# Dense blocks four slices ahead, and the first 1000 nodes' chunks before the last four, in a two-layer graph kernel

### What is the reference?

```python
h = maximum(layernorm(x), 0)
for layer in (1, 2):                       # own weights each
    msg = concat([h[src], edge_attr], -1) @ W_msg.T
    agg = segment_sum(msg, dst, N)
    gi, gh = agg @ Wih.T + bih, h @ Whh.T + bhh
    r = sigmoid(gi_r + gh_r); z = sigmoid(gi_z + gh_z)
    n = tanh(gi_n + r * gh_n)
    h = (1 - z) * n + z * h
out = x + h
```

### Which lines change?

Before a layer's loop, the first four slices of its first dense block run. In the loop, groups 1 to 9 go with a block's last three slices, group 10 with its sums' addition, and groups 13 to 24 with the next block's first four slices; in the last iteration groups 13 to 24 have no dense work. Chunks come in the order 4 to 45, 0 to 3, 46 to 49, and chunks 0 to 3 count as ready after the 12th group of the last iteration. In the first layer, ten dense attribute groups instead of six precede the loop, and the last iteration has four instead of eight. The preparation has five short operations more on VectorE, one iota, one memset and one select more on GpSimd. The diff, cut to its core:

```diff
-USED = 3 * SLICES
+LEAD = 4
+PLACED = 3 * (SLICES - LEAD)
+NEXT_AT = SLOTS - 3 * LEAD
+AFTER = 4
+DENSE_SUB = 2
+LATE_ATTR = (3, 7, 11, 13)
...
-    HEAD = DENSE - ITERS * ATTR
+    HEAD = DENSE - (ITERS - 1) * ATTR - len(LATE_ATTR)
+    DENSE_STEP = (ITERS - 1) * SUBS + DENSE_SUB
...
-        def order(layer):
+        def order(layer, last=False):
             if layer:
                 return [(q, q, None) for q in range(SLOTS)]
-            return [(q, None, q // AR) if q % AR == AR - 1 else (q, q - q // AR, None) for q in range(SLOTS + ATTR)]
+            at = LATE_ATTR if last else tuple(range(AR - 1, SLOTS + ATTR, AR))
+            found, gi, ai = [], 0, 0
+            for q in range(SLOTS + len(at)):
+                if q in at:
+                    found.append((q, None, ai))
+                    ai += 1
+                else:
+                    found.append((q, gi, None))
+                    gi += 1
+            return found
         def place(layer, it, q):
             return it * len(order(layer)) + q + (0 if layer else HEAD)
-        def place_in(layer, gi):
-            return gi if layer else gi + gi // (AR - 1)
+        def place_in(layer, gi, last=False):
+            return [q for q, g, ai in order(layer, last) if g == gi][0]
+        def dense_unit(gi, more):
+            if gi is None:
+                return None
+            if gi < PLACED:
+                return 0, LEAD + gi // 3, gi % 3
+            if gi >= NEXT_AT and more:
+                return 1, (gi - NEXT_AT) // 3, gi % 3
+            return None
...
         def chunk_at(i):
+            at = i + ROT - (CHUNKS - AFTER) * ((i + ROT + AFTER + 64 - CHUNKS) >> 6) + (CHUNKS - AFTER - ROT) * (
+                (i + AFTER + 64 - CHUNKS) >> 6) - CHUNKS * ((i + 64 - CHUNKS) >> 6)
             if isinstance(i, int):
-                return (i + ROT) % CHUNKS
-            c = i + ROT - CHUNKS * ((i + ROT + 64 - CHUNKS) >> 6)
...
-            nc.gpsimd.memset(gidx[:, 0:DENSE], float(STEPS))
+            nc.gpsimd.memset(gidx[:, 0:DENSE], float(DENSE_STEP))
...
             nc.gpsimd.affine_select(out=late[:, :], in_=late[:, :], compare_op=ALU.is_ge, fill=0.0,
-                                    base=-(CHUNKS - ROT - 1), pattern=[[0, 1]], channel_multiplier=1)
+                                    base=-(CHUNKS - 1), pattern=[[0, 1]], channel_multiplier=1)
+            nc.gpsimd.affine_select(out=dense_on[:, :], in_=dense_on[:, :], compare_op=ALU.is_ge, fill=0.0,
+                                    base=-(CHUNKS - AFTER - ROT), pattern=[[0, 1]], channel_multiplier=1)
...
-                def chunk(i, groups_done, blocks_done, packs_done):
+                def chunk(i, groups_done, blocks_done):
...
                     nc.tensor.matmul(ps_nh, wT[:, layer, 7, :], h_ch[:, :], start=True, stop=True)
-                    pe.wait_ge(pack_kept, packs_done + 2)
                     nc.tensor.matmul(ps_r, wT[:, layer, 5, :], h_ch[:, :], start=True, stop=False)
...
                 if layer == 0:
                     for p in range(HEAD):
                         attr_group(p, p % AR, p // AR)
-                with pe.Fori(0, ITERS) as it:
+                for sl in range(LEAD):
+                    for k in range(PACKS):
+                        pack(block_of(layer, 0), sl, k)
+                    slice_multiply(block_of(layer, 0), sl)
+                def iteration(it, more):
                     blk = block_of(layer, it)
-                    for q, gi, ai in order(layer):
+                    places = order(layer, not more)
+                    for q, gi, ai in places:
                         attr_n = attr_use(it, q)
                         if gi is None:
                             attr_group(place(layer, it, q), slot(layer, q), attr_n)
                         else:
                             group(place(layer, it, q), slot(layer, q), gi % RING, P,
                                   attr_n, gather_use(layer, it, gi))
-                            sl, phase = divmod(gi, 3)
-                            if gi >= USED:
-                                if gi == USED:
-                                    window_of_block(blk)
-                            elif phase < 2:
-                                pack(blk, sl, 2 * phase)
-                                pack(blk, sl, 2 * phase + 1)
+                        unit = dense_unit(gi, more)
+                        if gi == PLACED:
+                            window_of_block(blk)
+                        elif unit is not None:
+                            ahead, sl, phase = unit
+                            if phase < 2:
+                                pack(blk + ahead, sl, 2 * phase)
+                                pack(blk + ahead, sl, 2 * phase + 1)
                             else:
-                                slice_multiply(blk, sl)
-                        last = q + 1 == len(order(layer))
+                                slice_multiply(blk + ahead, sl)
+                        last = q + 1 == len(places)
                         if last or (gi is not None and gi % RING == RING - 1 and gi + 1 < SLOTS):
                             u = SUBS - 1 if last else gi // RING
                             ready_chunks(pe, it * SUBS + u,
-                                         lambda i: chunk(i, place(layer, it, q + 1) + layer * ORDERED[0], blk + last,
-                                                         blk * (SLICES * PACKS) + min((u + 1) * 2, SLICES) * PACKS))
+                                         lambda i: chunk(i, place(layer, it, q + 1) + layer * ORDERED[0],
+                                                         blk + (u + 1 >= DENSE_SUB)))
+                with pe.Fori(0, ITERS - 1) as it:
+                    iteration(it, True)
+                iteration(ITERS - 1, False)
                 group(TAIL[layer], TAIL[layer] % AR, 0, REST, TAIL[layer] // AR, gather_use(layer, ITERS, 0))
                 overflow(pe, over_body)
-                last_chunks(pe, lambda i: chunk(i, ORDERED[0] + layer * ORDERED[1], (layer + 1) * ITERS,
-                                                (layer + 1) * (ITERS * SLICES * PACKS)))
+                last_chunks(pe, lambda i: chunk(i, ORDERED[0] + layer * ORDERED[1], (layer + 1) * ITERS))
...
+            nc.vector.scalar_tensor_tensor(out=low_touch[:, :], in0=base_all[:, :], scalar=float(ROT * CHUNK),
+                                           in1=gidx[:, :], op0=ALU.is_lt, op1=ALU.mult)
...
+            nc.vector.tensor_reduce(dense_need[:, :], low_touch[:, :], AX.X, ALU.max)
...
+            nc.vector.tensor_tensor(dense_need[:, :], dense_need[:, :], dense_on[:, :], ALU.mult)
             chained(nc.vector.tensor_tensor(need[:, :], need[:, :], late[:, :], ALU.max))
+            chained(nc.vector.tensor_tensor(need[:, :], need[:, :], dense_need[:, :], ALU.max))
...
+                def head_slices():
+                    for sl in range(LEAD):
+                        for k in range(2, PACKS):
+                            if sl == 0:
+                                lo_pack(0, k)
+                            pack_of(block_of(layer, 0), sl, k)
+                        for k in range(2):
+                            pack_of(block_of(layer, 0), sl + 1, k)
...
                     for k in range(2):
                         lo_pack(0, k)
                         pack_of(0, 0, k)
+                    head_slices()
...
                         onehot_of(q, gathered(0, q), slot(1, q), dst_use(1, 0, q))
+                    head_slices()
                     dve.wait_ge(agg_cleared, CHUNKS)
...
+                        add_window(place(layer, it, q), g, slot(layer, q), P, gi is not None)
+                        onehot_after(it, q, places, more)
+                        if gi == PLACED:
                             add_block(it, blk, place(layer, it, q + 1))
...
+                for sl in range(LEAD):
+                    for k in range(PACKS):
+                        pack(block_of(layer, 0), sl, k)
                 if layer == 1:
                     for k in range(SUBS):
                         act.wait_ge(hr_loaded[k], 16 * len(PARTS))
                 keep_rows(0)
...
```

More of the change, by code:

```diff
@@ L66, in build @@
     assert FULL == DENSE + STEPS * RING and 0 < REST < P and E == FULL * GROUP + REST * TILES
+    assert NEXT_AT % 3 == 0 and PLACED < DENSE_SUB * RING <= NEXT_AT
     assert N == CHUNKS * CHUNK and H == P and sum(X_LOADS) == LN_STEPS and CHUNKS < 64
@@ L196, in build @@
         late = start_only(P, 1)
+        cend_own = start_only(P, 1)
+        dense_on = start_only(P, 1)
+        dense_need = start_only(P, 1)
         need = start_only(P, 1)
@@ L221, in build @@
         spans = start_only(P, NSTAT)
+        low_touch = start_only(P, NSTAT)
         over = start_only(VC, 2)
@@ L427, in chunk_at @@
         def chunk_at(i):
+            at = i + ROT - (CHUNKS - AFTER) * ((i + ROT + AFTER + 64 - CHUNKS) >> 6) + (CHUNKS - AFTER - ROT) * (
```

(99 more changed lines are left out.)

### What does the profiler show before the change?

One profiled execution on the slowest core, in us unless ns is written; L12 is line 12 of the kernel. 1 busy time (PEld: TensorE's weight loads), 2 busy tenths in 40 slices (PEclk: granted clock), 3 DMA queues, 4 the chain that ended last, 5 costly groups with the idle time before them and its releaser, 6 DMA issues.

```text
span 3196.4 us, 74048 instructions
## 1 busy us (share of the span) xinstructions
PE 2436.1 (76%) x20375; PEld 2156.7 (67%) x20376; DVE 1526.9 (48%) x4894; ACT 727.8 (23%) x2049; POOL 2321.4 (73%) x2386
## 2 busy tenths in 40 slices
PE   1888878788888889898847667677767777777777
PEld 1777767777777777787737666566666666666665
DVE  7644444544555554555524343443434444444544
ACT  6211212122222222232221112112212122222222
POOL 3777777777777777777537777777777777777772
PEclk9978888889889898898878778778878788787787
DMA  7333333333333333333252222222222222222221
GB/s 200 95 87 89 91 87 89 91 88 91 91 92 89 89 96 91 87 96 85 74 115 54 55 57 59 55 58 59 61 57 59 61 62 62 61 61 61 64 63 40
DMA packets 352773, 249.44 MB, mean 78 GB/s; under 512 B 226511, under 2 KB 314839, under 8 KB 352479
## 3 DMA queue, kind: packets, MB, share of 16 engines
q0 software_dynamic: 74496, 152.46, 18.8%
q1 hardware_dynamic: 255117, 70.98, 10.7%
q10 hardware_dynamic: 22866, 22.53, 2.4%
HBM read 226.51 MB, written 19.20 MB: 77 GB/s over the span
## 4 chain that ended last, share of the span: by engine, by line
POOL 45%; PE 23%; issue 18%; DVE 5%; DMA 2%; DVEq 2%; ACT 2%; ACTq 1%; POOLq 1%; SPq 1%
POOL rows L667 45%; PE ps_v L768 6%; PE ps_win L808 5%; PE ps_win L792 3%; DVEq L1191 1%; PE ps_d L872 1%; PE ps_b L886 1%; PE ps_b L885 1%; PE ps_d L901 1%; DMA rows<-h_table,idx 1%; DMA rows<-x_table,idx 1%; PE ps_a L892 1%; ACT hr L1377 1%; DVEq L1221 1%; PE ps_c L894 1%
## 5 line engine op out<-in xcount | busy, mean ns | idle before, releaser
L667 POOL DMA_INDIRECT rows<-x_table,idx x1156 | 1147.6, 993 | 408.9 <-issue 346.9
L667 POOL DMA_INDIRECT rows<-h_table,idx x1156 | 1149.6, 994 | 402.2 <-issue 348.9
L808 PE MATMUL ps_win<-onehot,rows 128*128 128x80 f32 x4624 | 750.3, 314 | 395.3 <-DMA rows<-x_table,idx 291.4
L808 PEld LDWEIGHTS ps_win<-onehot,rows 128*128 128x128 f32 x4624 | 667.4, 222 | 454.9 <-issue 229.6
L768 PE MATMUL ps_v<-hr,a_blk 125*128 125x128 f32 x4800 | 702.8, 315 | 0.0
L768 PEld LDWEIGHTS ps_v<-hr,a_blk 125*128 125x128 f32 x4800 | 686.1, 231 | 0.0
L1119 DVE SCALAR_TENSOR_TENSOR v_hot<-v_cur,lane 128x42 bf16<-128x42 f32 (+13 forms) x1180 | 435.9, 425 | 187.6 <-PE ps_q L761 175.9
L1403 ACT COPY a_blk<-ps_q 125x224 f32<-125x224 f32 (+5 forms) x504 | 223.6, 480 | 1202.5 <-PE ps_q L761 1121.8
L792 PE MATMUL ps_win<-onehot,attr 128*64 128x80 f32 x3128 | 311.5, 252 | 121.0 <-DVE onehot L1134 81.6
L792 PEld LDWEIGHTS ps_win<-onehot,attr 128*64 128x64 f32 x3128 | 258.2, 148 | 164.5 <-DVE onehot L1134 89.3
L1134 DVE TENSOR_TENSOR onehot<-lane,rel 128x320 f32<-128x320 f32 x682 | 338.6, 496 | 23.4
(11 more groups left out here) (189 smaller groups left out, 1758.6 us busy)
## 6 DMA issues: line engine op xcount, KB each, us to landing
attr<-in_edge_attr_dram SPq DMA_DIRECT2D x390, 128.0 KB
rows<-h_table,idx POOLq DMA_INDIRECT x1156
rows<-x_table,idx POOLq DMA_INDIRECT x1156
dst_in<-in_dst_dram SPq DMA_DIRECT2D x678, 2.0 KB
idx<-in_src_dram SPq DMA_DIRECT2D x576, 2.0 KB
x_table<-out_sb ACTq DMA_DIRECT2D x50, 125.0 KB
attr<-in_x_dram ACTq DMA_DIRECT2D x50, 125.0 KB
out_dram<-out_sb ACTq DMA_DIRECT2D x50, 125.0 KB
```

Source lines behind the costliest of these rows:

```text
L667: nc.gpsimd.indirect_dma_start(out=rows[0:parts, s, j, :], out_offset=None, in_=table[:, :], in_offset=bass.IndirectOffsetOnAxis(ap=idx[0: ...
L808: mm = nc.tensor.matmul(ps_win[r % 2][:, 0:WIN], rows[0:parts, rr, j, :], onehot[0:parts, r % 2, j, :], start=(j == 0), stop=(j == TILES - 1))
```

### How fast was the old version?

| what | value |
|---|---|
| time, median of 3 runs | 3199.79 us (3197.8 to 3202.44) |
| profiled execution's own time | 3198.12 us |
| span of its trace | 3196.4 us |
| GpSimd busy | 2321.4 us (73%) |
| TensorE busy | 2436.1 us (76%) |
| VectorE / ScalarE busy | 1526.9 / 727.8 us |
| gathers, x1156 in each layer | 993 and 994 ns each |
| chain that ended last, by engine | POOL 45%, PE 23%, issue 18%, DVE 5% |

### What did the forecast say?

The prediction took GpSimd's gathers to set the pace, the time being their stream plus each layer's head and tail. Its terms, -54 + 39 + 8 + 12 = +5 us, gave about 3204 us, range 3188 to 3217.

### Did it help?

Run time went up by 1.4%.

The changed kernel took 3248.18 us (median of 4 runs, 3247.03 to 3249.53) against 3201.11 us of the kernel before beside it: ratio 1.0145, 95% interval 1.0129 to 1.0161. The profiled execution took 3247.03 us, its span is 3245.2 us, 48.8 us more than before.

A forecast was written before the change was run, and what follows sets the result against it.

The forecast's parts named there:

- slower: The whole kernel: the side on which the changed kernel takes longer than the kernel before, chance 0.42.
- Tails: Each layer's end: four of five node chunks after the last group move ahead, giving back about 54 us over both layers.
- The last iterations' gathers: Each layer's last iteration: the prediction gave no term for these gathers going faster or slower by themselves.
- First layer's head: First layer's start: first sum, behind four more attribute groups and four slices, comes at about 142; gathers stand some 39 us.
- Second layer's head: Second layer's start: the slices wait for the first half of the node rows, an estimated 8 us.
- Five chunks in a row: After group 12 of each layer's last iteration: four moved chunks join one due there, costing 6 us per layer, 12.
- the ring of gathered groups: At the five chunks of each last iteration: gathers already made cover some 27 of the chunks' about 31 us.
- Nothing between head and tail: Iterations between each layer's head and its last iteration: the prediction gave no term, so no change there.

### Why the prediction missed

The prediction had the side right, slower, and took 3204 us, +5, in a range of 3188 to 3217; measured were 3248 us. The main cause of the loss is that GpSimd's gathers, which set the pace, came to stand for TensorE: at the layers' heads (41.7 + 9.0 us), behind the five chunks of each last iteration (31.5 us) and in the first layer's iterations 8 to 11 (40.7 us), 123 us in all. The shorter tails gave back 57 us and the last iterations' gathers, with less dense work beside them, 14 us. Most of what was not foreseen is the 40.7 us, and 28.3 of these come from a longer formula for a chunk's number. Step by step:

- **Tails, -54 predicted.** Four of the five chunks at each layer's end move ahead. From a layer's last gather to the next layer's first, and to the end, it took 57.8 and 58.0 us before, 28.7 and 29.9 in the changed kernel: -57. The term was right, its parts less so: with the old chunk order put back and the dense lead kept these were still 51.6 and 51.7 us, so the moved chunks gave 45 us, where 50 were meant, and the lead 12, where 4 were meant for the blocks' sums. That the sum came so close is luck.
- **The last iterations' gathers, left out of the sum.** Without the standing behind the chunks, the last iteration's 96 gathers, up to the start of the next one, took 123.2 us in the first layer (134.9 before) and 122.6 in the second (124.5 before), 14 us less. With the old chunk order and the lead kept they took 123.2 and 122.8, so this comes with the lead and not with the chunks. The likely reason, not tried by itself, is that half of these groups have no dense work any more.
- **First layer's head, 39 predicted.** The seventh group's gather waits for the first sum, which now follows four slices: 41.7 us. Leaving most of TensorE's part of these slices out cut the standing to 30.8 us and the first iteration from 166.1 to 155.6 us in the trace, so the term counts in full.
- **Second layer's head, 8 predicted.** 9.0 us.
- **Five chunks in a row, 12 predicted.** Measured were 14.7 and 16.8 us, 31.5 in all. The step that failed here is that the ring of gathered groups would cover 27 of the 31 us. In the first layer the chunks ran the 31 us foreseen, from 1599.3 to 1630.4 us, but GpSimd stood from 1618.3 on, 19 us after they began: TensorE had summed group 12 then, and GpSimd was already in group 15. In the second layer the ring covered 24 us, but the chunks ran 39 us, from 3140.3 to 3179.5, the first of them with a wait of 4.8 us for the block's sums. With the old chunk order this standing was gone, so it is the chunks'.
- **Nothing between head and tail.** This is the step that failed most: the sum was made of heads, tails and the last iterations, and held the stream of gathers unbroken elsewhere. The first layer's iterations 8 to 11 lost 40.7 us. There TensorE has hardly any slack: over these four iterations it waited 11.3 us for rows in the kernel before, and not at all in the changed one, where it is the limit. The new order of chunks needs a longer formula for a chunk's number, three shifted terms instead of one, computed on TensorE and on ScalarE in every chunk; the prediction put these lines of the diff at nothing. With the short formula in the loop, and the order unchanged, the four iterations lasted 510.3 instead of 538.6 us, and the kernel took 3229.0 us, ratio 1.0084 to before instead of 1.0145. The long formula alone in the kernel before cost a ratio of 1.0035 (1.0017 to 1.0053) and these iterations 5.8 us, little more than two traces of alike kernels differ by there (3.9 us), so most of the 28.3 us needs the long formula and the dense lead together. The formula's own 0.42 us to a chunk would be 8.4 us for the 20 chunks there, an estimate; nearly all of the 28.3 us shows as matmuls that took longer, 470.8 us against 442.6, at a granted clock of 0.84 against 0.89. Why the clock was lower is not shown.

Two other reasons were not borne out as the main ones for these iterations. Running the second sixth's chunks three groups later moved TensorE's 46.5 us of waiting for the block's sums into waits for one-hots, and the kernel took 3245.5 us. Regaining 11 us at the head left these iterations at 532.5 us, and with the short formula they came down to 510.3 us though the head stood as long as before that edit.

What the moved chunks are worth by themselves can be read from two kernels that both use the short formula in the loop and keep the dense lead: with the old chunk order the kernel took 3237.0 us (1.0098 to 1.0136 of before), with the new one 3229.0 us (1.0062 to 1.0106). The move gains some 8 us, the intervals just overlapping; the lead that it needs, with the old chunk order, costs 39 us over the kernel before (3198.3 us beside it).

The page "Perfetto Trace Analysis" of the Trainium skill says under "Optimization Strategy" that a kernel can have several regimes whose most-contended engine changes over time. The traces agree: GpSimd limits the first layer's iterations 2 to 7, which last the same in both kernels (747.7 and 747.1 us), and TensorE iterations 8 to 11 of the changed kernel.

Open: 510.3 us are still 12.4 us more than the 497.9 us of the kernel before. The dense lead should hold them, as order and index cost are the old ones there; what of the lead does it was not tried. One candidate stands in the traces: with the short formula TensorE still waited 15.4 us in these iterations for the block's sums at a chunk, and not at all in the kernel before. Moving that wait was tried only with the long formula.

### What carries over to other kernels?

A term that runs before a stream's first dependent step costs its full length beyond what the ring covers, even if it takes work out of a stretch with slack; price the head as carefully as the tail. Before holding a stream unbroken, look at each engine's slack by stage and not over the span: the second engine of this kernel was within 11 us of being the limit for 498 us, and with the dense lead in place 0.4 us more to each chunk tipped it. Lines of a diff that only compute an index are instructions in the loop of every engine that uses it.

### What did the runs show of the hardware?

Two more shifted terms in a run-time index, put alone into the kernel before, cost 0.23 us of TensorE's time per chunk (its "issue" before a chunk's first dependent matmul rose from 6.7 to 29.9 us over 100 chunks) and 0.19 us through ScalarE (its gate was waited for 38.9 us instead of 20.3). The page "Perfetto Trace Analysis", section "Sequencer Loop", of the Trainium skill says that an engine's sequencer reads the next instruction, queues it if it is one for the engine, and executes a control instruction in microcode. The trace agrees in that this time shows as "issue" before the matmul, with no busy row of its own.

TensorE's clock went with the loss: over iterations 8 to 11 the granted clock was 0.88 before, 0.84 in the changed kernel and 0.89 with the short formula, and the matmuls of nearly the same work took 441.9, 470.8 and 442.6 us. With the long formula alone in the kernel before they were 0.89 and 441.9 us, so in these iterations the longer formula did not lower the clock by itself; why it was lower with the dense lead is not shown. Of the 28.3 us that the short formula gave back in these iterations, nearly all shows as TensorE's busy time and little as its waits.
